# Given rows fetched repeated to all partitions instead of spread by one-row products

**Profiler page.** The page is one execution under the profiler, slowest core; times in us unless marked ns, Lnnn a source line. Parts: engine busy times, 40 slices in busy tenths (PEclk is TensorE's granted clock), DMA queues, the critical chain, the costliest instruction groups (busy, mean ns, idle before and its releaser), DMA issues.

```text
span 151.5 us, 2492 instructions; the slowest of 8 cores (149.0 to 151.5 us)
## 1 busy us (share of the span) xinstructions
PE 145.2 (96%) x980; PEld 129.5 (85%) x980; DVE 79.8 (53%) x119; ACT 72.5 (48%) x154; POOL 17.7 (12%) x23
## 2 busy tenths in 40 slices
PE   5999999999999999999999999999998999999992
PEld 5579997989899869987998899889987997788861
DVE  0123028884336591864573386256048899813572
ACT  3130435626167855815671774184316999530110
POOL 2013000195030030003000200300400000000100
PEclk9999999999999999999999999999999999999999
DMA  4999999999999999999999999999999700000001
GB/s 105 165 279 375 316 319 342 364 328 318 329 346 361 334 341 359 333 325 337 329 332 351 344 324 320 352 326 341 321 324 350 277 17 2 0 0 0 4 0 69
DMA packets 7645, 39.26 MB, mean 259 GB/s; under 512 B 1233, under 2 KB 1489, under 8 KB 3538
## 3 DMA queue, kind: packets, MB, share of 16 engines
q1 hardware_dynamic: 7634, 39.10, 77.5%
HBM read 38.84 MB, written 0.26 MB: 258 GB/s over the span
## 4 chain that ended last, share of the span: by engine, by line
PE 75%; DMA 13%; ACT 4%; DVE 3%; issue 2%; SPq 1%; DVEq 0%; ACTq 0%
PE bank L430 31%; DMA ffn_w<-in_w_lora_b 8%; PE bank L464 8%; PE bank L456 8%; PE bank L458 7%; DMA raw<-in_weights 5%; PE bank L518 4%; PE bank L504 4%; PE bank L353 3%; PE bank L539 2%; ACT high L612 2%; PE bank L363 1%; PE bank L384 1%; ACT probs L631 1%; DVE ot_lo L768 1%
## 5 line engine op out<-in xcount | busy, mean ns | idle before, releaser
L744 DVE TENSOR_TENSOR low<-raw,high 128x1024 fp32r<-128x1024 f32 x32 | 39.4, 1256 | 17.9 <-ACT high L612 17.8
L612 ACT CAST high<-raw 128x1024 fp32r<-128x1024 f32 x32 | 32.4, 1046 | 11.0 <-DMA raw<-in_weights 7.1
L430 PE MATMUL bank<-ctx_raw,raw 128*128 128x128 f32 x256 | 32.6, 285 | 0.3 <-DMA raw<-in_weights 0.3
L430 PEld LDWEIGHTS bank<-ctx_raw,raw 128*128 128x128 f32 x256 | 31.6, 200 | 0.9 <-issue 0.5
L430 PE MATMUL bank<-cross_t,raw 128*128 128x128 f32 x256 | 30.1, 275 | 0.0
L430 PEld LDWEIGHTS bank<-cross_t,raw 128*128 128x128 f32 x256 | 29.5, 192 | 0.2
L335 POOL TENSOR_TENSOR bias<-bias,mask_add 128x512 f32<-128x512 f32 x8 | 11.2, 1406 | 64.3 <-DMA bias<-in_pos_bias 64.3
L631 ACT ACTIVATE probs<-probs,neg_max 128x128 f32<-128x128 f32 x32 | 12.5, 393 | 3.5 <-DVE neg_max L755 3.5
L456 PE MATMUL bank<-high,ctx_hi 128*128 128x512 f32 x32 | 14.1, 441 | 0.0
L458 PE MATMUL bank<-high,ctx_lo 128*128 128x512 f32 x32 | 12.6, 395 | 0.0
L456 PE MATMUL bank<-high,ot_hi 128*128 128x512 f32 x28 | 11.5, 412 | 0.2 <-DVE ot_lo L768 0.2
(11 more groups left out here) (125 smaller groups left out, 168.1 us busy)
## 6 DMA issues: line engine op xcount, KB each, us to landing
raw<-in_weights SPq DMA_DIRECT2D x31, 1024.0 KB, 17.4
bias<-in_pos_bias SPq DMA_DIRECT2D x8, 256.0 KB, 15.6
raw<-in_weights SPq DMA_DIRECT2D x2, 512.0 KB, 7.9
ffn_w<-in_w_base SPq DMA_DIRECT2D x1, 1024.0 KB, 18.3
qkv_w<-in_w_qkv SPq DMA_DIRECT2D x1, 768.0 KB, 7.7
ffn_w<-in_w_routed SPq DMA_DIRECT2D x1, 272.0 KB, 9.2
ctx_raw<-in_ctx_t SPq DMA_DIRECT2D x1, 256.0 KB, 2.8
x_rows<-in_x SPq DMA_DIRECT2D x1, 256.0 KB, 7.5
```

The lines of the kernel that those rows point to most:

```text
L430: ins = pe.matmul(to[:, cols(head)], raw[s][:, C * c + P * head:C * c + P * (head + 1)], of[:, cols(c)], start=c == 0 and head == 0, stop= ...
L612: act.copy(high_part[n % HIGH_RING][:, at], raw[i % RAW_RING][:, at]).then_inc(hi_ready, 1)
L744: dve.tensor_tensor(low_part[s][:, at], raw[s][:, at], high_part[n % HIGH_RING][:, at].bitcast(F32), ALU.subtract).then_inc(lo_ready, 1)
```

**Timings so far.**

- median of 3 runs: 152.42 us (152.11 to 152.65)
- time of the profiled execution: 153.41 us
- its span (slowest core, core 1): 151.5 us
- spans of the eight cores: 149.0 to 151.5 us
- TensorE busy: 145.2 us, 96%
- VectorE / ScalarE / GpSimd busy: 79.8 / 72.5 / 17.7 us
- moved by DMA: 39.26 MB

**Task.**

```python
x = x + attn(layernorm(x), Wqkv, bqkv, Wo, bo)            # one head of 128, q/k/v from 512 columns
x = x + xattn(layernorm(x), ctx, mask, position_bias, ln_weight, w_q, w_k, w_v, w_out)
x = x + ffn(layernorm(x), base_W, router_W, lora_A, lora_B)

def xattn(hidden, key_value, ...):                        # 32 heads of 128, 128 rows, 512 columns
    x = rmsnorm(hidden) * ln_weight
    q, k, v = x @ w_q.T, key_value @ w_k.T, key_value @ w_v.T      # each weight 4096 x 512
    p = softmax(where(mask, q @ k.T + position_bias, -inf))
    return hidden + (p @ v) @ w_out.T                     # w_out 512 x 4096

def ffn(x, ...):                                          # 8 experts of rank 16, the best 2 of each row
    return x @ base_W.T + 2 * sum_e gate_e * (x @ lora_A[e]) @ lora_B[e]
```

**Patch.** The given rows are no longer fetched as one row ahead of everything. One DMA reads them repeated into all 128 partitions; it is issued behind the fetch of piece 1. The products with ones, their copies by ScalarE and the waits for them are gone. Ten identity products instead of six stand at the head of TensorE's list. The ORDER lists of TensorE, ScalarE and VectorE are changed in several places, also far behind the front. (The diff adds paths for split K and Q pieces too; all K and Q pieces stay in the list of those multiplied as they come, so these paths run nothing.)

```diff
 TENSOR_ORDER = [
-    ("warm_up", 6, False), ("given",), ("project", "K", 0, 0), ("warm_up", 5, True), ("own_rows",),
-    ("project", "K", 0, 1), ("own_qkv",), ("own_scores",), ("project", "K", 1, 0), ("own_turn",),
-    ("project", "K", 1, 1), ("own_weigh",), ("project", "V", 0, 0), ("own_out",), ("project", "V", 0, 1),
+    ("warm_up", 10, False), ("project", "K", 0, 0), ("warm_up", 5, True), ("own_rows",), ("project", "K", 0, 1),
+    ("own_qkv",), ("own_scores",), ("project", "K", 1, 0), ("project", "K", 1, 1), ("own_turn",), ("own_weigh",),
+    ("project", "V", 0, 0), ("own_out",), ("project", "V", 0, 1), ("project", "V", 0, 2), ("project", "K", 2, 0),
...
-    ("project", "O", 3, 0), ("project", "O", 3, 1), ("project", "O", 3, 2), ("project", "K", 7, 0), ("turn_probs", 4),
-    ("project", "K", 7, 1), ("weigh", 4), ("project", "Q", 5, 0), ("project", "Q", 5, 1), ("project", "V", 7, 0),
-    ("scores", 5), ("project", "V", 7, 1), ("project", "V", 7, 2), ("project", "Q", 6, 0), ("project", "Q", 6, 1),
-    ("project", "Q", 7, 0), ("scores", 6), ("turn_probs", 5), ("project", "Q", 7, 1), ("weigh", 5),
-    ("project", "O", 4, 0), ("scores", 7), ("ffn_ones",), ("project", "O", 4, 1), ("project", "O", 4, 2),
+    ("project", "K", 7, 0), ("project", "K", 7, 1), ("project", "Q", 5, 0), ("project", "Q", 5, 1),
+    ("project", "V", 7, 0), ("scores", 5), ("project", "V", 7, 1), ("turn_probs", 4), ("project", "V", 7, 2),
+    ("project", "Q", 6, 0), ("project", "Q", 6, 1), ("turn_probs", 5), ("weigh", 4), ("project", "Q", 7, 0),
+    ("project", "Q", 7, 1), ("scores", 6), ("weigh", 5), ("ffn_ones",), ("scores", 7), ("project", "O", 4, 0),
...
 VECTOR_ORDER = [
...
-    ("low", 11, 0), ("normalise", 4), ("ffn_sums",), ("weigh", 4), ("low", 11, 1), ("scores", 5), ("low", 12, 0),
-    ("low", 12, 1), ("normalise", 5), ("low", 13, 0), ("low", 13, 1), ("scores", 6), ("low", 14, 0), ("low", 14, 1),
+    ("low", 11, 0), ("low", 11, 1), ("ffn_sums",), ("normalise", 4), ("scores", 5), ("low", 12, 0), ("normalise", 5),
+    ("low", 12, 1), ("low", 13, 0), ("low", 13, 1), ("weigh", 4), ("low", 14, 0), ("scores", 6), ("low", 14, 1),
...
-            sp.dma_start(given_row[:, :], given_rows[:, 2 * P:]).then_inc(given_loaded, 16)
             sp.dma_start(ctx_raw[:, :], ctx_t).then_inc(ctx_loaded, 16)
...
             sp.dma_start(qkv_w[:, :], w_qkv).then_inc(qkv_loaded, 16)
             fetch(1)
+            sp.dma_start(given[:, :], given_rows[:, 2 * P:].to_broadcast([P, P + 2 * C])).then_inc(given_loaded, 16)
             fetch(2)
...
-                pool.wait_ge(given_ready, 1)
+                pool.wait_ge(given_loaded, 16)
...
                 if later:
-                    pe.wait_ge(given_ready, 1)
                     pe.wait_ge(first_half_loaded, 16)
                 for _ in range(n):
                     pe.matmul(SPARE[:, 0:P], ident[:, :], ident[:, :], start=True, stop=True)
 
-            def given_spread():
-
-                pe.wait_ge(ones_ready, 1)
-                pe.wait_ge(given_loaded, 16)
-                for to, at in GIVEN_PARTS:
-                    ins = pe.matmul(to[:, 0:at.stop - at.start], ones[0:1, :], given_row[:, at], start=True, stop=True)
-                ins.then_inc(given_done, 1)
-
```

More of the change, by code:

```diff
@@ L43 @@
 SPLIT_NO = {piece: n for n, piece in enumerate(SPLIT)}
+TURNS = [piece for piece in SPLIT if piece[0] in "QK"]
+TURN = {piece: t for t, piece in enumerate(TURNS)}
 RAW_RING = 8
@@ L56 @@
 TENSOR_ORDER = [
-    ("warm_up", 6, False), ("given",), ("project", "K", 0, 0), ("warm_up", 5, True), ("own_rows",),
-    ("project", "K", 0, 1), ("own_qkv",), ("own_scores",), ("project", "K", 1, 0), ("own_turn",),
-    ("project", "K", 1, 1), ("own_weigh",), ("project", "V", 0, 0), ("own_out",), ("project", "V", 0, 1),
-    ("project", "V", 0, 2), ("project", "K", 2, 0), ("project", "K", 2, 1), ("cross_rows",), ("project", "V", 1, 0),
-    ("project", "V", 1, 1), ("project", "V", 1, 2), ("project", "Q", 0, 0), ("project", "Q", 0, 1),
@@ L62 @@
[L62 to L71, removed]
@@ L72 @@
-    ("project", "Q", 4, 1), ("project", "V", 6, 0), ("scores", 4), ("project", "V", 6, 1), ("project", "V", 6, 2),
-    ("project", "O", 3, 0), ("project", "O", 3, 1), ("project", "O", 3, 2), ("project", "K", 7, 0), ("turn_probs", 4),
-    ("project", "K", 7, 1), ("weigh", 4), ("project", "Q", 5, 0), ("project", "Q", 5, 1), ("project", "V", 7, 0),
-    ("scores", 5), ("project", "V", 7, 1), ("project", "V", 7, 2), ("project", "Q", 6, 0), ("project", "Q", 6, 1),
-    ("project", "Q", 7, 0), ("scores", 6), ("turn_probs", 5), ("project", "Q", 7, 1), ("weigh", 5),
@@ L77 @@
-    ("project", "O", 4, 0), ("scores", 7), ("ffn_ones",), ("project", "O", 4, 1), ("project", "O", 4, 2),
-    ("turn_probs", 6), ("project", "O", 5, 0), ("project", "O", 5, 1), ("weigh", 6), ("turn_probs", 7),
-    ("project", "O", 5, 2), ("weigh", 7), ("project", "O", 6, 0), ("project", "O", 6, 1), ("project", "O", 6, 2),
-    ("last",), ("ffn",),
+    ("warm_up", 10, False), ("project", "K", 0, 0), ("warm_up", 5, True), ("own_rows",), ("project", "K", 0, 1),
+    ("own_qkv",), ("own_scores",), ("project", "K", 1, 0), ("project", "K", 1, 1), ("own_turn",), ("own_weigh",),
@@ new lines @@
+    ("project", "V", 0, 0), ("own_out",), ("project", "V", 0, 1), ("project", "V", 0, 2), ("project", "K", 2, 0),
+    ("project", "K", 2, 1), ("cross_rows",), ("project", "V", 1, 0), ("project", "V", 1, 1), ("project", "V", 1, 2),
+    ("project", "Q", 0, 0), ("project", "Q", 0, 1), ("project", "V", 2, 0), ("project", "V", 2, 1), ("scores", 0),
+    ("project", "V", 2, 2), ("project", "K", 3, 0), ("project", "K", 3, 1), ("project", "Q", 1, 0), ("turn_probs", 0),
+    ("project", "Q", 1, 1), ("weigh", 0), ("project", "V", 3, 0), ("scores", 1), ("project", "V", 3, 1),
@@ new lines @@
+    ("project", "V", 3, 2), ("project", "O", 0, 0), ("project", "O", 0, 1), ("project", "O", 0, 2), ("turn_probs", 1),
+    ("project", "K", 4, 0), ("weigh", 1), ("project", "K", 4, 1), ("project", "Q", 2, 0), ("project", "Q", 2, 1),
+    ("project", "V", 4, 0), ("scores", 2), ("project", "V", 4, 1), ("project", "V", 4, 2), ("project", "O", 1, 0),
+    ("project", "O", 1, 1), ("project", "O", 1, 2), ("turn_probs", 2), ("project", "K", 5, 0), ("weigh", 2),
+    ("project", "K", 5, 1), ("project", "Q", 3, 0), ("project", "Q", 3, 1), ("project", "V", 5, 0), ("scores", 3),
@@ new lines @@
+    ("project", "V", 5, 1), ("project", "V", 5, 2), ("project", "O", 2, 0), ("project", "O", 2, 1),
+    ("project", "O", 2, 2), ("turn_probs", 3), ("project", "K", 6, 0), ("weigh", 3), ("project", "K", 6, 1),
+    ("project", "Q", 4, 0), ("project", "Q", 4, 1), ("project", "V", 6, 0), ("scores", 4), ("project", "V", 6, 1),
+    ("project", "V", 6, 2), ("project", "O", 3, 0), ("project", "O", 3, 1), ("project", "O", 3, 2),
+    ("project", "K", 7, 0), ("project", "K", 7, 1), ("project", "Q", 5, 0), ("project", "Q", 5, 1),
@@ new lines @@
+    ("project", "V", 7, 0), ("scores", 5), ("project", "V", 7, 1), ("turn_probs", 4), ("project", "V", 7, 2),
+    ("project", "Q", 6, 0), ("project", "Q", 6, 1), ("turn_probs", 5), ("weigh", 4), ("project", "Q", 7, 0),
+    ("project", "Q", 7, 1), ("scores", 6), ("weigh", 5), ("ffn_ones",), ("scores", 7), ("project", "O", 4, 0),
+    ("project", "O", 4, 1), ("project", "O", 4, 2), ("turn_probs", 6), ("project", "O", 5, 0), ("project", "O", 5, 1),
+    ("weigh", 6), ("turn_probs", 7), ("project", "O", 5, 2), ("weigh", 7), ("project", "O", 6, 0),
@@ L81 @@
+    ("project", "O", 6, 1), ("project", "O", 6, 2), ("last",), ("ffn",),
 ]
 SCALAR_ORDER = [
[L83 to L96, removed]
+    ("ctx",), ("own_rows",), ("take", "K", 0), ("own_qkv",), ("own_scores",), ("take", "K", 1), ("own_turn",),
@@ new lines @@
+    ("high", 0, 0), ("own_weigh",), ("high", 0, 1), ("take", "V", 0), ("high", 1, 0), ("high", 1, 1),
+    ("take", "K", 2), ("cross_rows",), ("take", "V", 1), ("high", 2, 0), ("high", 2, 1), ("take", "Q", 0),
+    ("take", "V", 2), ("exp", 0), ("take", "K", 3), ("high", 3, 0), ("high", 3, 1), ("turn_probs", 0),
+    ("take", "Q", 1), ("high", 4, 0), ("weigh", 0), ("high", 4, 1), ("exp", 1), ("take", "V", 3), ("turn_probs", 1),
+    ("high", 5, 0), ("high", 5, 1), ("weigh", 1), ("high", 6, 0), ("take", "K", 4), ("high", 6, 1), ("take", "Q", 2),
@@ new lines @@
+    ("exp", 2), ("take", "V", 4), ("high", 7, 0), ("turn_probs", 2), ("high", 7, 1), ("high", 8, 0), ("weigh", 2),
+    ("high", 8, 1), ("take", "K", 5), ("take", "Q", 3), ("exp", 3), ("take", "V", 5), ("high", 9, 0), ("high", 9, 1),
+    ("turn_probs", 3), ("high", 10, 0), ("high", 10, 1), ("weigh", 3), ("take", "K", 6), ("take", "Q", 4),
+    ("high", 11, 0), ("high", 11, 1), ("take", "V", 6), ("exp", 4), ("take", "K", 7), ("take", "Q", 5),
+    ("high", 12, 0), ("exp", 5), ("turn_probs", 4), ("high", 12, 1), ("high", 13, 0), ("turn_probs", 5),
@@ L97 @@
```

(80 more changed lines are left out.)

**After the run.** New time over old: 1.018, so slower.

The changed kernel takes 155.22 us (median of four runs, 154.85 to 155.41) against 152.38 us for the kernel before: a ratio of 1.018 (95% interval 1.016 to 1.021), 2.8 us slower. The profiled execution took 155.41 us, its slowest core's span is 153.5 us; the spans of the eight cores are 151.7 to 153.5, on average 152.4 where they were 149.8.

A forecast was written before the change was run, and what follows sets the result against it. TensorE is the busy engine, but VectorE's wait for the last feed-forward weights swallows the front's gain. 114.7 + 2.2 + 36.5 = 153.4 us span; 1.9 over the 152.4 median less 0.4 gives 153.9 us, range 151.3 to 155.2.

The forecast's parts named there:

- the reordered tail: The changed orders toward the end of the kernel: 0.4 us taken off the forecast time.
- More bytes delay the late landings: DMA stream: the given rows, repeated, 0.59 MB, put about 1.7 us ahead of every later piece, 1.3 us net.
- The front gains 1 to 2 us: TensorE's start: without one-row products, K0 and the second warm-up shrink to half, at most 3 us; 1 to 2 us taken.
- The clock: TensorE's front: if ten identity products raise the clock early and it stays up, K0 and the second warm-up shrink to half.
- The normalise of group 4 behind the adding-up holds the end: VectorE's late stretch: normalise now behind the last feed-forward weights' wait, so group 4's turn starts at 114.7 us with longer DMA.
- The rival: Last feed-forward weights land early enough, since a quicker front issues fetches sooner; the front's gain stays, about 151.0 us; faster 0.25.

**Why the prediction was right in its direction, and where a step of it failed.**

The prediction was 153.9 us, slower by 1.5; measured were 155.2, slower by 2.8.

Part of that miss is in the arithmetic and not in the kernel. The sum ended at a span of 153.4 us, and the slowest cores of the profiled execution measured 153.5. That is partly luck: on core 0 the landing came 0.7 us later than the sum had it (113.84 instead of 113.1), and from the turn of group 4 to the end it took 0.7 us less (38.0 instead of 38.7). The sum was then compared with a span of 151.5 us, from an execution of 153.41 us that was itself 1.0 us above the median of the kernel before; the difference was added to the median, and 0.4 us were taken off for the reordered tail.

The main cause of the outcome is the repeated fetch. It puts 0.59 MB ahead of the third weight piece (V0) in a DMA stream that has no gap until 120 us, so that piece and all behind it land later, the last feed-forward weights at 112.5 us instead of 110.3. With that fetch alone taken away (its tile filled on the chip) the kernel took 1.001 times the time before (0.997 to 1.006); with the fetch kept and the old orders put back it took 1.022 times (1.016 to 1.027).

**More bytes delay the late landings: right in kind, too small.** The prediction took 1.3 us net: 1.7 us for the bytes at 335 GB/s, less 0.4 for the earlier start. Measured were 2.2 us. This is the term that was mis-sized: the pace itself drops while these rows are fetched, from 332 to 276 GB/s over 12 to 20 us (averages of the cores). That is 56 x 8 = 0.45 MB not moved, another 1.3 us at 338 GB/s, of which about half comes back: the stream is 0.16 MB ahead by 12 us, since it starts earlier (0.5 us, near the 0.4 predicted), and it runs faster from 20 to 30 us (351 GB/s instead of 342). By 30 us 8.42 MB have been moved instead of 8.62, so the net loss of pace is 0.2 MB, 0.6 us, and with 1.7 us for the bytes that makes 2.3. The long stretch (24 to 100 us) runs at 337 and 338 GB/s. (The Trainium skill, page "DMA: Bandwidth & Descriptors", section "Where 436 GB/s comes from", puts the limit of a core's share of HBM at about 358 GB/s, which binds transfers from HBM; the trace's 338 lies just below it. Single windows of 4 us go above it, up to 371 GB/s on core 3 of the kernel before from 12 to 16 us.)

**The front gains 1 to 2 us: right until about 17 us, then wrong.** At the own scores (the self-attention's product of q and k) TensorE was 1.9 us ahead (16.9 us instead of 18.8). The prediction looked for the place where this would be swallowed only at 112 us. It was swallowed at V0, within 8 us, by two things. The first is the new order, which the prediction costed only in the tail: both halves of K1 and the copy of its product now stand ahead of the cast of V0, so from the own scores to V0's first product 5.8 us pass instead of 4.05 on cores that wait for no weights in between. With the fetch taken away this held on all eight cores, V0 started at 22.6 us instead of 22.9, the scores of group 0 came only 0.4 us sooner than before (38.7 instead of 39.1), and the time was no better than before. (This is read from the traces; the old orders without the fetch were not run.) The second is the fetch: the weights of V0 come behind the extra bytes, V0 started at 24.1 us and the scores of group 0 came at 41.1. So the front lost 2.0 us. On most cores the late landing hides that, but not on all: on one of the two slowest (core 2) TensorE waited 3.77 us for V0, had half the clock until 30 us, and was still 1.7 us later at the turn of group 4 than the landing would have made it.

**The clock.** The prediction let the ten identity products raise it early. Behind them K0's first half took 2.0 to 2.3 us on five of the eight cores, where before it took 3.8 on seven; on two it still took 3.75, on one 3.0. (These are durations: the granted clock reads 1.00 for the first 12 us of core 0 in the kernel before, though K0's first half took 3.78 us. What the one-row products had to do with it wasn't tested.) On core 0 the idle time ahead of V0 gave it back: a granted clock of 0.50, 1.2 GHz, from 24 to 27 us. (The Trainium skill, page "TensorE: Matmul & The Clock Gate", section "What's actually happening", says that an idle TensorE falls to 1.2 GHz and that activity releases it to 2.4; the trace agrees, with 0.50 behind an idle stretch of 3.28 us.) The prediction had the rise, not the fall.

**The normalise of group 4 behind the adding-up holds the end: the wait was there, the price was not its own.** VectorE now adds up the last feed-forward weights, which land late, before it normalises group 4, and the turn of group 4 stands behind both. It waited 0.3 to 1.6 us on seven cores and started at 115.5 us on core 0, where the prediction had 114.7; from there to the end were 38.0 us (38.7 predicted). But with the old neighbourhood put back, normalise ahead of adding-up, the kernel took 1.019 times the time before (1.011 to 1.027), as long as with the change's order (1.018). The wait went on to piece 28, which lands at 115 to 116 us and which the exponentials of group 5 stand behind: the turn of group 5 started at 119.4 us on average with either order. So the step "the new place costs what the wait shows" failed: in a stretch where all data come by one full stream, taking away the wait for one landing leaves the wait for the next.

**The rival**, a quicker front lets every fetch be issued sooner, about 151.0 us: it didn't happen. A fetch issued sooner into a full stream doesn't land sooner; without the repeated fetch the last feed-forward weights were added at 110.2 us instead of 110.3, though TensorE was 2.1 us ahead at the own scores.

What stays open is why the pace drops. As many bytes read from 128 different places dropped it as well on six of eight cores (263 to 278 GB/s) and took 1.021 times the time before; the number and the size of the packets were not varied. How much of the loss would remain with the old pace is open too. One core of that run moved 368 GB/s, and there the last feed-forward weights were added at 110.4 us and the span was 150.4, near the averages before (110.3 and 149.8); it is one core of one execution. Nor was the adding-up without any wait measured cleanly: moved behind piece 13 it held up VectorE for 2.67 us at a bad place, and the kernel took 1.030 times the time before.

**What to carry to other kernels.**

Where the DMA share is full from the first piece to the last, price every byte put ahead of the stream as a delay of all later landings, and look for the first product that waits for one of them: a gain on the engine in front of that place is spent there. When an order is changed along with it, compare the time between two marks with no wait for data between them: that shows what the order costs by itself, 1.8 us here. Spreading a 4.6 KB row on the chip cost TensorE time of which little was needed elsewhere (K0's first half started at 8.6 us on average, and at 7.1 without it); fetching it 128 times costs 0.59 MB of the scarce thing. And before a wait is called the price of an order, look what the next instruction behind it waits for.

**What the runs showed of the hardware that was not expected.**

- A full DMA share doesn't mean a full pace: with the 576 KB fetch of 4,608-byte rows among the 1 MB fetches, the share stayed at 0.95 to 1.00 on core 0 while the rate fell from 352 and 326 GB/s to 265 and 280 over two windows of 4 us.
- Reading one row 128 times is not dearer than reading 128 rows of the same size: 1.018 times the time before against 1.021.
- The same front came out differently on the cores of one execution of the changed kernel: on three cores K0's first half began right behind the identity products, at 5.5 to 6.0 us; on the other five it waited 0.9 to 3.4 us for its weights and began at 7.1 to 9.0 us.
